# Rounds of one graph in the last sweep, idle products on a blank tile, and a new order of work

## What was changed

- A tile `blank` is set to zero by VectorE as its first instruction, and the idle products read it in place of the diagonal tile `ident`. They wait for it alone.
- The order of the rows is changed, so that the gain and the shift of the first norm lie in two banks, each with a row of the final norm beside it; each of the first norm's rows has its own count, and the final norm's rows follow once the first norm is done.
- In the last sweep (n = 7) a round is four heads of one graph, from half of two banks, in place of two heads of both graphs. A round's mask product is two instructions there. Rounds 0 and 1 are graph 0, rounds 2 and 3 graph 1.
- The lists of all engines but SyncE's are put in another order, in some 150 places.

```diff
-ROWS = ["ln1_g", "ln1_b", "bv", "bo", "ln2_g", "ln2_b", "b2", "hop_bv", "gamma", "beta"]
+ROWS = ["ln1_g", "gamma", "ln1_b", "beta", "bv", "bo", "ln2_g", "ln2_b", "b2", "hop_bv"]
+        blank = sb("blank", [128, 128])
+        def parts(n, r):
+
+            if n == SWEEPS - 1:
+                return [(r // 2, half, r % 2 * 2 + i, half, i) for half in range(KH) for i in range(2)]
+            return [(j, half, r, j, half) for j in range(PAIR) for half in range(KH)]
...
             def normalise_round(n, r):
 
                 pool.wait_ge(shares_ready, n * ROUNDS + r + 1)
-                part = probs[n % 2][:, :, r:H:4, :]
+                if n == SWEEPS - 1:
+                    part = probs[n % 2][:, r // 2, :, :].rearrange("p (h c) n -> p h c n", h=KH)
+                    part = part[:, :, r % 2 * 2:r % 2 * 2 + 2, :]
+                else:
+                    part = probs[n % 2][:, :, r:H:4, :]
...
                 for _ in range(times):
-                    nc.tensor.matmul(idle_bank[:, 0:N], ident[:, :], ident[:, :], start=True, stop=True)
+                    nc.tensor.matmul(idle_bank[:, 0:N], blank[:, :], blank[:, :], start=True, stop=True)
...
+            def spread_row(r, done):
+
+                for k in range(KH):
+                    last = nc.tensor.matmul(row_bank[r // 2][:, r % 2 * F + k * 128:r % 2 * F + (k + 1) * 128],
+                                            col(ROWS[r], k).broadcast_to([128, 128]), ident[:, :],
+                                            start=True, stop=True)
+                last.then_inc(done, 1)
+
+            def spread_ln1(i):
+
+                if i == 0:
+                    pe.wait_ge(cols_loaded, 16)
+                    pe.wait_ge(consts_ready, 2)
+                spread_row(2 * i, ln1_rows_spread)
+
+            def spread_final(i):
+
+                if i == 0:
+                    pe.wait_ge(normed, 1)
+                spread_row(2 * i + 1, rows_spread)
...
             def transpose_probs(n, u):
                 j, half = u // KH, u % KH
-                if u == 0:
+                if n == SWEEPS - 1:
+                    pe.wait_ge(normalised, n * ROUNDS + 2 * (j + 1))
+                    pe.wait_ge(round_masked, n * ROUNDS + 3 + u // 2)
+                elif u == 0:
                     pe.wait_ge(normalised, (n + 1) * ROUNDS)
                 if n + 1 < SWEEPS:
 
-                    pe.wait_ge(round_masked, (n + 1) * ROUNDS + u + 1)
+                    pe.wait_ge(round_masked, (n + 1) * ROUNDS + (u + 1 if n < SWEEPS - 2 else 3 + u // 2))
...
-            pe.wait_ge(consts_ready, 2)
+            pe.wait_ge(blank_ready, 1)
 
 
             keep_busy(6, att_bank)
-            spread_rows(0)
-            spread_rows(1)
+            keep_busy(2, up_bank)
+            spread_ln1(0)
+            spread_ln1(1)
+            keep_busy(4, att_bank)
+            transpose_input(0)
+            keep_busy(2, att_bank)
+            spread_final(0)
+            spread_final(1)
             spread_rows(2)
-            keep_busy(2, up_bank)
-            transpose_input(0)
-            keep_busy(4, att_bank)
             feature_major(0, 0)
             feature_major(0, 1)
-            keep_busy(2, att_bank)
             spread_rows(3)
+            spread_rows(4)
             scores(0, 0)
...
             transpose_probs(1, 1)
             transpose_probs(1, 2)
-            feature_major(3, 1)
             transpose_probs(1, 3)
-            mlp_transpose(0)
             weigh(1, 0)
             weigh(1, 1)
             weigh(1, 2)
+            mlp_transpose(0)
             weigh(1, 3)
...
             forward(1, 0, 0)
             forward(0, 3, 1)
+            values(7)
             back(1, 0, 0)
             back(0, 3, 1)
             forward(1, 1, 0)
             forward(1, 0, 1)
+            back(1, 1, 0)
+            back(1, 0, 1)
+            forward(1, 2, 0)
+            forward(1, 1, 1)
             transpose_probs(6, 0)
-            back(1, 0, 1)
-            back(1, 1, 0)
             transpose_probs(6, 1)
-            forward(1, 1, 1)
-            forward(1, 2, 0)
+            back(1, 2, 0)
+            back(1, 1, 1)
             transpose_probs(6, 2)
-            back(1, 1, 1)
-            back(1, 2, 0)
-            values(7)
+            transpose_probs(6, 3)
...
         def _(dve):
+            nc.vector.memset(blank[:, :], 0.0).then_inc(blank_ready, 1)
...
+                if n == SWEEPS - 1:
+                    j = r // 2
+                    for i in range(2):
+                        of = score_bank[r % 2 * 2 + i][:, 2 * j * N:2 * (j + 1) * N]
+                        of = of.rearrange("p (h n) -> p h n", h=KH)
+                        last = nc.vector.tensor_tensor(
+                            of, of, keep[p % 2][:, j, :].unsqueeze(1).broadcast_to([128, KH, N]), ALU.mult)
+                    last.then_inc(round_kept, 1)
+                    return
```

More of the change, by code:

```diff
@@ L392, in _ @@
             normalise_round(4, 3)
-            add_b2(3)
[L394 to L399, removed]
+            add_b2(2)
+            normalise_round(5, 0)
+            z_part(1)
+            normalise_round(5, 1)
+            hop_mask(2)
+            hop_residual(1)
+            add_b2(3)
+            hop_mask(3)
             normalise_round(5, 2)
             normalise_round(5, 3)
-            hop_mask(3)
             normalise_round(6, 0)
@@ L495, in values, with spread_rows @@
                 last.then_inc(v_ready, 1)
-            def spread_rows(i):
+            def spread_row(r, done):
[5 more added lines that the diff above has]
+            def spread_ln1(i):
                 if i == 0:
                     pe.wait_ge(cols_loaded, 16)
[L501 to L506, removed]
+                    pe.wait_ge(consts_ready, 2)
[4 more added lines that the diff above has]
+                spread_row(2 * i + 1, rows_spread)
+            def spread_rows(i):
+                spread_row(2 * i, rows_spread)
+                spread_row(2 * i + 1, rows_spread)
             def scores(n, u):
@@ L677, in _ @@
             transpose_input(1)
-            spread_rows(4)
+            values(0)
             feature_major(1, 0)
             feature_major(1, 1)
-            values(0)
             transpose_input(2)
@@ L687, in _ @@
             feature_major(2, 0)
+            values(1)
             feature_major(2, 1)
-            values(1)
             transpose_probs(0, 0)
@@ L720, in _ @@
             up(0, 0)
+            output(1)
             values(3)
-            output(1)
+            up(0, 1)
             transpose_probs(2, 0)
@@ L738, in _ @@
             weigh(2, 3)
+            down(0, 2)
+            down(0, 3)
+            up(1, 0)
             transpose_input(4)
-            up(1, 0)
             output(2)
@@ L808, in _ @@
             transpose_probs(5, 1)
+            transpose_input(7)
+            back(0, 1, 0)
             back(0, 0, 1)
-            back(0, 1, 0)
-            transpose_input(7)
+            transpose_probs(5, 2)
+            forward(0, 2, 0)
             forward(0, 1, 1)
-            forward(0, 2, 0)
-            transpose_probs(5, 2)
-            transpose_probs(5, 3)
+            feature_major(7, 0)
             back(0, 2, 0)
             back(0, 1, 1)
-            feature_major(7, 0)
+            transpose_probs(5, 3)
             forward(0, 3, 0)
@@ L821, in _ @@
             feature_major(7, 1)
+            back(0, 3, 0)
             back(0, 2, 1)
-            back(0, 3, 0)
             scores(7, 0)
@@ L852, in _ @@
             transpose_probs(7, 1)
+            back(1, 3, 1)
+            back(2, 0, 0)
             transpose_probs(7, 2)
             transpose_probs(7, 3)
-            back(2, 0, 0)
-            back(1, 3, 1)
+            forward(2, 0, 1)
+            forward(2, 1, 0)
             forward(3, 0, 0)
-            forward(2, 1, 0)
-            forward(2, 0, 1)
             forward(3, 0, 1)
-            back(3, 0, 0)
             back(2, 0, 1)
             back(2, 1, 0)
+            back(3, 0, 0)
             back(3, 0, 1)
+            forward(2, 1, 1)
+            forward(2, 2, 0)
+            forward(3, 1, 1)
+            back(2, 1, 1)
+            back(2, 2, 0)
+            back(3, 1, 1)
+            forward(2, 2, 1)
             forward(3, 1, 0)
[L866 to L869, removed]
+            forward(2, 3, 0)
+            forward(3, 2, 1)
+            back(2, 2, 1)
             back(3, 1, 0)
[L871 to L876, removed]
+            back(2, 3, 0)
             back(3, 2, 1)
-            back(2, 3, 0)
+            forward(2, 3, 1)
             forward(3, 2, 0)
-            forward(2, 3, 1)
+            back(2, 3, 1)
             back(3, 2, 0)
-            back(2, 3, 1)
             forward(3, 3, 1)
@@ L946, in exponentials @@
                 act.wait_ge(round_masked, n * ROUNDS + r + 1)
[L947 to L952, removed]
+                for j, half, lane, a, b in parts(n, r):
+                    h = lane + 4 * half
```

(119 more changed lines are left out.)

239 lines of the change are left out of this document (106 added, 133 removed).

## The computation

```python
# layer 0
nx = _ln(x, ln1_g, ln1_b)
q, k, v = nx @ wq + bq, nx @ wk + bk, nx @ wv + bv          # split in 8 heads
bias = where(adj > 0, 0.1 * adj * adj, -inf)
attn = softmax(q @ k.T / sqrt(32) + bias)
x1 = x + ((attn @ v) @ wo + bo)
x2 = x1 + (gelu(_ln(x1, ln2_g, ln2_b) @ w1 + b1) @ w2 + b2)
# layer 1
q, k, v = x2 @ Wq.T + bq, x2 @ Wk.T + bk, x2 @ Wv.T + bv
pros = softmax(where(adj == 0, -16384.0, q @ k.T))
z = v
for _ in range(4):
    z = 0.9 * (pros @ z) + 0.1 * v
y = x2 + z
out = (y - mean(y)) / sqrt(var(y) + 1e-5) * gamma + beta
```

## Where the time went without the edit

| | |
|---|---|
| median of 3 runs | 173.28 us (173.07 to 173.81) |
| the profiled execution, its own time | 173.56 us |
| its span, slowest core (all cores) | 171.8 us (170.4 to 171.8) |
| TensorE busy | 157.9 us (92%) in 1924 matmuls |
| VectorE busy | 137.5 us (80%) in 540 instructions |
| ScalarE busy | 132.5 us (77%) in 435 |
| GpSimd busy | 86.6 us (50%) in 93 |
| the chain that ended last | PE 62%, DVE 21%, ACT 9%, issue 5%, POOL 2% |

### Profiler output for the unedited kernel

One profiled execution on the slowest core, in us unless ns is written; L12 is line 12 of the kernel. 1 busy time (PEld: TensorE's weight loads), 2 busy tenths in 40 slices (PEclk: granted clock), 3 DMA queues, 4 the chain that ended last, 5 costly groups with the idle time before them and its releaser, 6 DMA issues.

```text
span 171.8 us, 5196 instructions; the slowest of 8 cores (170.4 to 171.8 us)
## 1 busy us (share of the span) xinstructions
PE 157.9 (92%) x1924; PEld 145.1 (84%) x1924; DVE 137.5 (80%) x540; ACT 132.5 (77%) x435; POOL 86.6 (50%) x93
## 2 busy tenths in 40 slices
PE   6999869999798999999999999999999899999940
PEld 6999859699597999999998999999999767788720
DVE  1679999998999996879854898860998199796994
ACT  3277999999899899659998593567979979995410
POOL 1724849698576238262444224960185042995032
PEclk9999999999999999999999999999999999999995
DMA  5999720000000000000000000000000000001222
GB/s 151 257 288 329 186 82 4 0 0 4 2 6 0 0 6 0 0 4 2 0 4 0 4 0 2 4 0 0 6 0 4 0 6 0 4 2 34 63 77 77
DMA packets 5689, 6.90 MB, mean 40 GB/s; under 512 B 544, under 2 KB 4896, under 8 KB 5664
## 3 DMA queue, kind: packets, MB, share of 16 engines
q1 hardware_dynamic: 5248, 6.29, 12.7%
q10 hardware_dynamic: 416, 0.28, 0.5%
HBM read 5.52 MB, written 1.05 MB: 38 GB/s over the span
## 4 chain that ended last, share of the span: by engine, by line
PE 62%; DVE 21%; ACT 9%; issue 5%; POOL 2%; POOLq 0%; ACTq 0%; DVEq 0%
PE bank L598 12%; PE bank L618 12%; PE bank L474 7%; PE bank L646 6%; DVE probs L1284 5%; PE bank L539 5%; PE bank L503 3%; PE bank L523 3%; PE bank L493 3%; PE bank L432 3%; ACT probs L950 3%; PE bank L568 2%; PE bank L655 2%; DVE raw_mlp L1343 2%; PE bank L449 2%
## 5 line engine op out<-in xcount | busy, mean ns | idle before, releaser
L308 POOL TENSOR_TENSOR probs<-probs,shares 128x512 f32<-128x512 f32 x32 | 33.8, 1072 | 45.7 <-DVE shares L1293 45.4
L950 ACT ACTIVATE probs<-probs,least 128x128 f32<-128x128 f32 x128 | 49.8, 401 | 0.7 <-DVE least L1284 0.5
L950 ACT ACTIVATION_READ_ACCUMULATOR probs<-probs,least 128x1 f32 x128 | 25.6, 200 | 0.0
L979 ACT ACTIVATE hid<-bank,cols 128x256 f32<-128x256 f32 x32 | 13.5, 476 | 9.4 <-PE bank L598 9.1
L618 PE MATMUL bank<-w_hi,hid_hi 128*128 128x256 f32 x64 | 18.4, 288 | 0.1
L963 ACT ACTIVATE probsT<-bank 128x512 f32<-128x512 f32 x32 | 17.3, 607 | 1.1 <-PE bank L539 1.1
L618 PE MATMUL bank<-w_lo,hid_hi 128*128 128x256 f32 x64 | 17.9, 279 | 0.0
L618 PE MATMUL bank<-w_hi,hid_lo 128*128 128x256 f32 x64 | 17.9, 279 | 0.0
L985 ACT ACTIVATE raw_mlp<-bank 128x256 f32<-128x256 f32 x32 | 11.8, 383 | 6.8 <-PE bank L646 6.0
L539 PE MATMUL bank<-ident,probs 128*128 128x128 f32 x128 | 17.0, 275 | 0.1
L1323 DVE CAST hid_hi<-hid 128x512 fp32r<-128x512 f32 x16 | 7.1, 445 | 10.5 <-PE bank L618 5.5
(11 more groups left out here) (136 smaller groups left out, 481.4 us busy)
## 6 DMA issues: line engine op xcount, KB each, us to landing
raw_mlp<-w SPq DMA_DIRECT2D x2, 1024.0 KB, 11.8
acts<-x_in SPq DMA_DIRECT2D x4, 256.0 KB, 7.3
out<-acts SPq DMA_DIRECT2D x8, 128.0 KB, 1.8
adj_sb<-adj_in SPq DMA_DIRECT2D x4, 128.0 KB, 7.9
wq_raw<-wq ACTq DMA_DIRECT2D x1, 256.0 KB, 3.9
wk_raw<-wk SPq DMA_DIRECT2D x1, 256.0 KB, 6.4
wv_raw<-wv SPq DMA_DIRECT2D x1, 256.0 KB, 7.1
wo_raw<-wo SPq DMA_DIRECT2D x1, 256.0 KB, 8.0
```

The lines of the kernel that those rows point to most:

```text
L308: nc.gpsimd.tensor_tensor(part, part, shares[n % 2][:, r, :, :].unsqueeze(3) .broadcast_to([128, PAIR, KH, N]), ALU.mult).then_inc(normali ...
L950: last = nc.scalar.activation(probs[n % 2][:, j, h, :], probs[n % 2][:, j, h, :], ACT.Exp, scale=-1.0, bias=least[n % 2][:, j, h:h + 1], a ...
L979: last = nc.scalar.activation(hid[d % 2][:, i, :], up_bank[:, i * PN:(i + 1) * PN], ACT.Gelu, bias=col("b1", m))
```

## Expected

TensorE was taken to bound the kernel from about 44 us on, so only its idle time, start or end could shrink: 0.4 + 0.6 + 0.6 = 1.6 us off 173.28, about 171.7 us, between 170.0 and 173.7.

## Measured

New time over old: 0.9982, so close to no change.

The changed kernel takes 173.31 us (median of 20 runs, 172.99 to 173.49), the kernel before 173.68 us beside it (20 runs, 173.07 to 173.85). The ratio is 0.9982, with a 95% interval of 0.9976 to 0.9988: 0.2 to 0.4 us faster. Forecast was a gain of 1.6 us, off the 173.28 us of the first three runs of the kernel before. In some runs the cores of one die end from 1 to 18 us later at a lower granted clock, and all figures here leave such runs out, and such cores of the one profiled execution that has them.

A forecast was written before the change was run, and what follows sets the result against it.

The forecast's parts named there:

- 0.4 us from the start: Start: blank tile and fewer gain-row passes bring first transposes near 7.5 instead of 8.88 us; about 0.4 us reaches the projection.
- 0.6 from a better filled stretch at 25 to 44 us: Between 25 and 44 us: weighing ahead of the MLP transpose and an earlier value product occupy TensorE, 0.6 us.
- 0.6 from the last sweep: Last sweep: values(7) pulled into TensorE's 1.36 us of idle time, and rounds of one graph, together 0.6 us.
- Half of the last transposes can start after two normalised rounds: Last sweep: rounds of one graph let half the last transposes start after two normalised rounds instead of four; within 0.6 us.
- the strongest counter-argument: Transposes of the sweep before wait for three masked rounds, not one, holding third-pair hops back 1.5 us; time 174.8 us.

## Review

### Why the prediction was wrong

It said 171.7 us, a gain of 1.6 us of three terms: 0.4 us from the start, 0.6 from a better filled stretch at 25 to 44 us, 0.6 from the last sweep. The measured gain is 0.37 us, and of the three terms only one half of the third showed as a gain of the mean core. Taken apart by kernels that had one part in the old or the new form, the mean core changed so: new start +0.14 us, new order up to 45 us +0.25, new middle +0.08, new lists at the end -0.71, new rounds +0.25. That is +0.01 us, as between the mean cores of the two kernels (171.19 and 171.20 us); each term is uncertain by some 0.1 us. **The main cause of the outcome is that the reordering's only gain on a core, 0.71 us at the end, is spent on what the rest costs: 0.25 us in the stretch up to 45 us (most of it a fall of TensorE's clock on a third of the cores), 0.25 for the new rounds, 0.22 for start and middle. What is left of the change, 0.37 us, is the slowest core coming nearer to the mean (171.84 to 171.47 us), which the new start brings.** Each kernel run with the new start has its slowest core 0.25 to 0.36 us behind the mean, each without it 0.58 to 1.25.

**The start.** It was to bring 0.4 us at the first projection. The mechanism was read rightly: fewer rows ahead of the first norm let VectorE's first centring start at 5.61 us on the mean of the cores (6.24 before, 5.4 forecast) and the first transposes at 7.50, as forecast. The sum that followed failed. It compared with 8.88 us, the core with the longest span in the profiled execution, where the mean of the cores is 8.36. And from a gain of 1.38 us (8.88 to 7.5) and sixteen new passes of rows that cost 1.8 it made 0.4, which does not follow unless the eight idle passes that stood there before are taken off, some 0.9 us. Four idle passes still stand beside the sixteen, so twenty have taken the place of eight: the first projection starts 2.65 us after the first transposes instead of 1.40. On the mean core it comes 0.39 us later than before. (The final norm's rows lie in the banks from which VectorE reads the first norm's, and are held until that norm is done. The Trainium skill, in "PSUM — Partial Sum Buffer", section "Terms", says that a write of TensorE and a read of VectorE in the same bank and the same 32 partitions at once are an error; no run here shows it.) What made the start worth something was not in the prediction: the moment at which TensorE's passes become twice as fast differs by 3 us between the cores, and the old start has 24 passes of rows ahead of the first transposes, so that their time hangs on that moment. With the new start alone the kernel took 173.41 us, 0.9987 of before, and its slowest core was 0.34 us behind the mean, where 0.65 was usual. The Trainium skill, in "TensorE: Matmul & The Clock Gate", section "What's actually happening", says that the number of slow products at the start varies from run to run. The trace agrees, and has it between the cores of one execution: 24 passes take 2.93 us on one core and 4.41 on another.

**The stretch up to 45 us.** The weighing ahead of the MLP transpose and the earlier value product were to fill TensorE's waits between 25 and 44 us and so to bring 0.6 us. This term failed in sign. With the old order put back there alone the kernel took 173.09 us and its mean core was 0.25 us shorter. (That kernel puts back all the order up to 45 us, so the two moves that the prediction names were not measured by themselves.) The waits of TensorE in the changed kernel (core 3, 16 to 47 us; total, times, longest) show a new gap:

```profile
PE bank L550 <- DVE least L1324: 1.2, 1, 1.2
...
PE bank L486 <- DVE xT_lo L1270: 0.6, 1, 0.6
```

VectorE now centres and scales the third input and squares two sets of edges ahead of the last two rounds of masks, and the scores of sweep 1 (L550) wait 1.2 us for those. The gap by itself is not the cost: all such waits together are 3.3 us there, and 3.8 with the old order put back. But on some cores the granted clock falls after it. The windows of core 0, of core 1 and of core 2 of the changed kernel show it (busy times of the five engines, then the granted clock, the DMA share and GB/s):

```profile
20.00:25.00 5.00, 2.92 (x46) 2.38 (x46) 5.00 (x24) 5.00 (x19) 4.00 (x5) 1.00 0.34 119
25.00:26.00 1.00, 1.00 (x7) 1.00 (x6) 1.00 (x10) 1.00 (x7) 0.82 (x1) 0.50 0.00 0
```

```profile
20.00:25.00 5.00, 3.16 (x48) 2.59 (x47) 5.00 (x24) 5.00 (x19) 3.40 (x4) 1.00 0.22 76
25.00:26.00 1.00, 0.74 (x6) 0.77 (x7) 1.00 (x5) 1.00 (x7) 1.00 (x2) 1.00 0.00 0
```

```profile
20.00:25.00 5.00, 2.89 (x47) 2.35 (x45) 5.00 (x25) 5.00 (x18) 3.73 (x4) 1.00 0.29 101
25.00:26.00 1.00, 1.00 (x9) 1.00 (x10) 1.00 (x8) 1.00 (x7) 1.00 (x2) 1.00 0.00 0
```

On core 0 TensorE was granted 0.50 from 25 us on, the lower of its two levels (1.2 GHz). On cores 1 and 2 the clock stayed at 2.4 GHz. How long TensorE was busy in the 5 us before does not tell them apart: 2.92 us on core 0, 3.16 on core 1, 2.89 on core 2. What does, in these traces, is how early a core is: in the profiled executions of the three kernels with the new order up to 45 us, the seven cores whose first scores started by 14.76 us fell to 0.50 near 25 us, and the seventeen that started at 14.80 us or later did not. Over all runs, 92 of the 280 cores of these kernels have a mean clock of 0.983 or less, and of the 536 cores of the five kernels with the old order none.

The starts of the calls show what the fall costs. From the first scores to the first up projection the seventeen cores took 31.54 to 31.57 us and the seven 32.34 to 32.53; from the first scores to the last transposes they took, by kernel and on the mean, 0.64 to 0.79 us more than the others. The final spans of such cores are only 0.13 to 0.27 us longer than the others, because they are the early ones: the fall takes their lead, 0.55 us in the changed kernel, and some more. An estimate from these figures: a third of the cores times 0.64 to 0.79 us is 0.21 to 0.26 us of the mean core. The order itself costs less: without a fall a core takes 149.12 us from the first scores to the last transposes, and 148.99 with the old order up to 45 us. That the fall comes with the new order is shown by the runs; which of its moves brings it was not taken apart.

**The last sweep.** Two claims were made in one term of 0.6 us. That the value product of sweep 7, values(7), pulled into TensorE's waits is worth something was right: with rounds and lists of the end put back the mean core is 171.66 us, with the rounds alone put back 170.95. That experiment moves all lists of the end together, so the share of values(7) is argued from the traces (it fills waits of 1.16 and 0.45 us), not measured by itself. "Half of the last transposes can start after two normalised rounds" was wrong. The transposes of sweep 7 start at 149.73 us in the changed kernel, and at 149.40 with the old rounds, which need all four. On core 3 GpSimd had scaled all four rounds by 149.15 us, before the transposes' turn came at 149.76, so nothing was won by needing two: what they wait for is their place in the list behind hops, and banks that ScalarE empties only after the last exponentials. And the strongest counter-argument was true in part: the new rounds make the transposes of the sweep before wait for three masked rounds instead of one, and cost 0.25 us of the mean core and 0.33 at the last transposes, where 1.5 us were feared. With the rounds put back alone the kernel took 173.07 us.

**The middle.** The prediction left it out, as TensorE is busy 39.91 of 40 us there, and for the time that was right: the new order between 45 us and the last scores, put alone into the kernel before, is 1.0001 of it. In the traces it looks like a gain, of 0.98 us at the last scores in that kernel. It is work put off: four exponentials of sweep 6 (1.55 us of ScalarE) moved behind the last projection, into the stretch where ScalarE and VectorE set the pace (ScalarE is busy 14.94 of the 16 us from 134 on). From the last scores to the last transposes a core takes 27.5 us in the kernel before, 28.5 with the new middle alone, and 28.3 in the changed kernel, so the 0.71 us of the new lists of the end only wins back a part of that.

**The range**, 170.0 to 173.7 us, holds 173.31, but only because it reached up to no gain at all. The gain is 0.37 us, not 1.6: a change within 0.5%, which the prediction gave a chance of 0.23, against 0.64 for faster.

### What to carry to other kernels

On a program of many cores, compare the mean core and the slowest core separately: a change can gain on the slowest alone, by making the start less dependent on when a core comes up to speed, with as little as possible of TensorE's work ahead of the first product that others wait for. After a reordering look at the granted clock core by core: a mean hides a fall that hits only the early ones. An earlier milestone in a reordered list is a gain only if the other engines have as little left to do at it as before, so count what was moved past it. Before work is grouped in another way, ask which buffer each group frees and who waits for it: here the groups were finer for the reader and coarser for the next writer, and the writer was the one that waited.

### What the runs showed of the hardware

- The spacing of TensorE's passes halves, from 0.213 to 0.112 us, at a moment that differs from core to core of one execution: 4.49 to 7.64 us in the kernel before, 4.13 to 7.11 in the changed one, though the first product starts at the same time on all cores (1.57 and 1.04). The windows print a granted clock of 1.00 for the whole of 0 to 9 us. But the first entry of the granted clock in the traces, 1.00, begins within 0.1 us of the moment at which the spacing halves, on each core, and nothing is recorded ahead of it.
- Where the clock does not fall, an offset of a core at the start is kept almost whole to the end, over 155 us of four engines that wait for one another: 1.48 us between cores 0 and 7 of the kernel before at the first transposes, 1.26 at the last.
- A fall of the granted clock to 0.50 in mid-kernel (cores 0 and 6 of the changed kernel, from 25 us or just before it to about 28) cost 0.88 us by the first up projection and 0.79 by the last transposes, counted from the first scores. It hit the two cores that were ahead, so their last transposes start at 164.35 and 164.31 us, those of the other six at 163.97 to 164.23.
- The slowest core of the changed kernel's profiled execution, core 0 with 171.2 us, is thus one that started early. In the kernel before it is one whose passes became fast late (core 4, at 7.43 us; core 7, where they did last, at 7.64, ended 0.07 us sooner).
